# A one-core audio tower: feed-forward tiles taken expert by expert, weights of seven experts split there, and the high half of the second normalisation on GpSimd

## Chip, core and metric

The kernel runs on one core of a Trainium2 chip. The metric is the device time of one launch in microseconds. The profile's engines are PE (TensorE), DVE (VectorE), ACT (ScalarE), POOL (GpSimd) and SP (SyncE, which only issues DMAs here; its queue is SPq in the rows).

## What is computed

64 sequences of 256 frames with 192 features go through three layers:

```python
# token layer: windows of 4 frames, stride 2, so P = 127 positions
A = tanh(x @ W_w.T + W_b + b); scores = A @ V_w.T + V_b
w = softmax(scores[:, idx], -1)
h = einsum('bpl,bplt->bpt', w, x[:, idx]) @ P_w.T + P_b
# attention over z = layernorm(h): 12 heads whose scores come from one latent of rank 64
latent = z @ basis_w.T
h = h + softmax(latent @ head_mats @ latent.T / 8) @ (z @ value_w.T + value_b)   # by head
# feed-forward over z = layernorm(h): 8 experts of 128 units, top 2 of the best 2 groups, and a shared one
h1 = z @ w1.T; h3 = z @ w3.T; y = (silu(h1) * h3) @ w2.T    # for each expert, weighed by its gate
h = h + sum over experts of gate * y + shared expert
```

Each float32 operand of most products is kept as a sum of two float16 numbers: a high half, and a low half that is the value minus the high half.

## The kernel before

The program is one instruction stream for each engine, written out by hand, with semaphores between them. No planner orders anything: the order on each engine is the order of the calls in its `step(it)` function.

**The walk.** Steps 0 to 77 take the 64 sequences through the token layer, the attention, both layer norms and the gate's logits. In step `it` each engine works on many sequences at once, each at another stage, so `first_norm(it - 7)` is the first normalisation of sequence it - 7, and `second_lo(it - 13)` the low half of the second normalisation of sequence it - 13. In full flow a step handles one sequence from end to end in sum, and I call the time from one step to the next on the same engine a round. ACT's tanh (L555) stands once in every round and marks it.

**The second normalisation.** POOL makes the variance and its power (L437, L449) and the shift (L463). ACT then reads the row `res` twice: `second_hi` (L675) writes the float16 half into z2, `second_norm` (L666) writes the float32 value into xn2. POOL's `second_lo` (L492) subtracts one from the other, and PE transposes both halves (`second_transposes`), which ACT's `copy_z2T` (L685) stores into the tile z2T. z2T holds all 64 sequences until the end.

**The splits of the feed-forward weights.** The raw float32 weights of all nine experts (w1, w3, w2; the ninth is the shared one) are loaded into the end of z2T, which the late sequences overwrite. So all of them are split during the walk: POOL makes the high halves in 29 instructions, one in each of the steps 21 to 49 (L524, L529), DVE the low halves in 21 instructions between steps 23 and 47 (L869, L875):

```python
HI_SPLITS = {21 + m: ("w2", m) for m in range(5)}
HI_SPLITS.update({26 + m: ("w3", m) for m in range(12)})
HI_SPLITS.update({38 + m: ("w1", m) for m in range(12)})
```

**The tail.** Then come 144 tiles (n = 0 to 143), each four sequences (508 columns) with one expert. The first 16 are the shared expert for the 16 groups of four sequences, then group by group eight experts. PE takes tiles in pairs: `full_rows` (8 matmuls of 508 columns), `half_rows` (2 of 64 rows for each tile of the pair), `down` (12 matmuls of 192 columns). ACT makes `silus` (L693) and `inner_his` (L704), DVE `inners` (L1032) and `accumulate` (L1044), POOL `inner_los` (L503). All product tiles write the eight PSUM banks, which carry the names of the walk (tok_b, pool_b, lat_b_, s_bank for h1 and h3; q_bank, max_b, ctx_b, turn_b for y), and silu and inner lie in q_a and q_b. The 64-row matmul of w3 reads a copy `zd` of z2T on the other partitions; SP fills its three slots by DMA (`copy_last_block`, L363), one for each of the first 16 tiles and then one for each group. SP also stores each group's result (L375) when its eighth expert is added.

**The queue of the walk.** In each step SP issues ten DMAs: two q_b<-q_lows (L308), one q_b<-max_hlT (L315), one load of windows (L285), one of tokens (L276), one score shift (L292) and four q_a<-q_pair (L300), each behind a wait for its data. PE's `scores(0, ...)` waits for the last of them.

Of the kernel before, what the change touches and what calls it, by code (L numbers as in the profile page):

```python
# [45 lines left out]
NH, R = 12, 64  # L46
# [29 lines left out]
LO_SPLITS = {23 + m: ("w2", m) for m in range(5)}  # L76
LO_SPLITS.update({28 + m + m // 4 * 4: ("w3", m) for m in range(8)})
LO_SPLITS.update({40 + m: ("w1", m) for m in range(8)})
OVERWRITES = {18: (5, 5), 27: (17, 13), 45: (29, 21)}
# [23 lines left out]
def audio_tower(nc, x, x_t, w_tok, b_tok, v_tok, vb_tok, p_tok, attn_w, attn_vb, core, head_res,  # L103
                gate_w, gate_b, w1, w3, w2, eye, out):
    with ExitStack() as ctx:
# [104 lines left out]
        ffn = {"w1": (W1, w1_raw, w1_hi, w1_lo), "w3": (W3, w3_raw, w3_hi, w3_lo)}  # L210

# [14 lines left out]
        for name, width in sizes:  # L226
# [16 lines left out]
            "ffn_hi", "ffn_lo", "zd_in0", "zd_in1", "zd_in2",  # L243
# [26 lines left out]
        def _(sp):  # L270
# [84 lines left out]
            def copy_last_block(k):  # L355

                if k < 2 * NG:
                    g = k % NG
                    if k < NG:
                        sp.wait_ge(s["z2T_copied"], TB * (g + 1))  # L360
                    if k >= 3:
                        sp.wait_ge(s["h3_psum"], k - 2 if k < NG + 3 else NG + E * (k - NG - 2))
                    sp.dma_start(zd[R:128, k % 3, :].rearrange("p (b n) -> p b n", b=TB),  # L363
                                 z2T[0:R, TB * g:TB * g + TB, 1, :]).then_inc(s[f"zd_in{k % 3}"], 16)
# [5 lines left out]
            for k in range(NG + 3):  # L370
                copy_last_block(k)
# [6 lines left out]
            for g in range(NG - 1):  # L378

                sp.wait_ge(s["acc_done"], E * (g + 1) + NG)  # L380
                store(TB * g, TB)
                copy_last_block(NG + 3 + g)
# [7 lines left out]
        def _(pool):  # L390
# [49 lines left out]
            def power_of(n):  # L440

                if both(n):
# [3 lines left out]
                    if n >= LAG + 2:  # L446
                        pool.wait_ge(s["z2_hi"], n - LAG - 1)
                        pool.wait_ge(s["xn2"], n - LAG - 1)
# [37 lines left out]

            def second_lo(n):

                if on(n):
                    pool.wait_ge(s["xn2"], n + 1)  # L490
# [15 lines left out]
            def step(it):  # L506
                second_lo(it - 13)
# [11 lines left out]
                if it in HI_SPLITS:  # L519
                    name, m = HI_SPLITS[it]  # L520
                    pool.wait_ge(s["ffn_scaled"], 1)
                    if name == "w2":
                        part = slice(2 * m, min(2 * m + 2, NE))
                        pool.tensor_scalar(w2_hi[:, part, :], w2_raw[:, part, :], inverse[:, W2:W2 + 1], None,  # L524
                                           ALU.mult).then_inc(s["ffn_hi"], 1)
                    else:
                        (c, raw, hi, lo), tile = ffn[name], m // 4
                        cols = slice(m % 4 * FW // 12, (m % 4 + 1) * FW // 12)
                        pool.tensor_scalar(hi[:, tile, cols], raw[:, tile, cols], inverse[:, c:c + 1], None,  # L529
# [20 lines left out]
        def _(act):  # L550
# [118 lines left out]
            def second_hi(n):  # L669

                if on(n):
                    act.wait_ge(s["shift2"], n + 1)
                    if n >= 2:
                        act.wait_ge(s["z2T_psum"], n - 1)
                    act.activation(z2[:, n % 2, 0:D], res[:, n, :], ACT.Identity, bias=shift[:, (n + LAG) % 2, 1:2],  # L675
                                   scale=rstd[:, (n + LAG) % 2, 1:2]).then_inc(s["z2_hi"], 1)

# [29 lines left out]
            def step(it):  # L707
# [4 lines left out]
                second_hi(it - 12)  # L712
# [3 lines left out]
                second_norm(it - 12)  # L716
# [31 lines left out]

            for n in range(2, NE * NG):
                silus(n, n % 2)  # L750
                inner_his(n, n % 2)


        @block.vector
        def _(dve):
# [106 lines left out]
            def split_lo(name, m):  # L862
# [311 lines left out]
            for g in range(NG):  # L1174
                experts(g, last=(g == NG - 1))
# [376 lines left out]
```

## Time and profile before

| | |
|---|---|
| three runs | 1025.52, 1026.62, 1026.66 us; median 1026.62 |
| the profiled execution | 1025.71 us, span 1023.9 us |
| granted TensorE clock, mean | 0.994 |
| busy: PE, DVE, ACT, POOL | 966.0, 807.9, 692.7, 618.7 us |
| walk in full flow | about 60 to 540 us |
| tail | about 570 us to the end |
| PE, share of the chain that ended last | 60% |

The span is the time from the first to the last instruction; 1.8 us of the execution lie around it. A busy PE is not one at its peak, as the ends of matmuls are modelled. In the walk all four compute engines are busy for most of the time, in the tail PE alone.

### The profile page before, as it was taken

Reading aid. Unit: us, or ns where it says so; the run is one execution under the profiler, and the core shown is the slowest. Engines: PE = TensorE matmul, PEld = TensorE weight load, DVE = VectorE, ACT = ScalarE, POOL = GpSimd, SP = SyncE. Lnnn points to the kernel's source line nnn. Section 1 sums busy time; section 2 is a strip of 40 time slices with the busy share of each in tenths; the row PEclk is TensorE's granted clock in tenths of the full one; section 3 lists DMA queues with packets and bytes.
Section 4 is the critical chain, followed back from the end, with each engine's and each line's share of the span. In section 5 each row is a group of like instructions: output and inputs, shape, how many; then the busy total and the mean of one; then the engine's idle time right before and its main releaser. Section 6 shows DMA issues by size and latency. Waiting matters only on the chain.

```text
span 1023.9 us, 27302 instructions
## 1 busy us (share of the span) xinstructions
PE 966.0 (94%) x8611; PEld 690.7 (67%) x8611; DVE 807.9 (79%) x2576; ACT 692.7 (68%) x1715; POOL 618.7 (60%) x1057
## 2 busy tenths in 40 slices
PE   4599999999999999999998899999999999999997
PEld 3578877778877888888775455656555556556564
DVE  4499888899889988888886598777776777777776
ACT  1279988899989999999997534454444444444543
POOL 3477778888888888777863434444444444444443
PEclk9999999999999999999999899999999999999999
DMA  6556555555555556656533000000000000000001
GB/s 199 183 146 159 149 147 146 144 152 153 149 144 147 146 145 164 153 148 163 142 88 79 14 19 11 20 18 20 18 19 20 19 18 20 19 20 19 19 17 32
DMA packets 82956, 91.81 MB, mean 90 GB/s; under 512 B 28319, under 2 KB 73983, under 8 KB 82559
## 3 DMA queue, kind: packets, MB, share of 16 engines
q1 hardware_dynamic: 82383, 85.64, 32.4%
q10 hardware_dynamic: 432, 4.42, 1.1%
q8 instruction: 72, 1.18, 0.5%
q14 instruction: 69, 0.57, 0.2%
HBM read 43.79 MB, written 6.24 MB: 49 GB/s over the span
## 4 chain that ended last, share of the span: by engine, by line
PE 60%; DVE 17%; issue 8%; POOL 5%; ACT 4%; DMA 3%; SPq 3%; POOLq 0%; DVEq 0%; ACTq 0%
PE tok_b L1181 12%; PE s_bank L1181 9%; PE pool_b L1181 8%; PE max_b L1181 6%; PE lat_b_ L1181 6%; PE q_bank L1181 5%; PE ctx_b L1181 4%; PE turn_b L1181 4%; PE ctx_b L1338 3%; DVE row_max L961 2%; DVE res L1044 2%; DMA q_b<-max_hlT 2%; DVE stats L1009 2%; SPq L300 1%; DMA score<-score 1%
## 5 line engine op out<-in xcount | busy, mean ns | idle before, releaser
L503 POOL TENSOR_TENSOR q_b<-q_b,q_a 128x254 f16<-128x254 f32 x288 | 187.0, 670 | 259.4 <-ACT q_a L704 259.3
L704 ACT ACTIVATE q_a<-q_b 128x254 f16<-128x254 f32 x288 | 115.7, 415 | 111.5 <-DVE q_b L1032 111.5
L961 DVE TENSOR_REDUCE row_max<-max_b 127x4 f32<-127x508 f32 x192 | 131.4, 684 | 35.1 <-PE max_b L1181 33.2
L1181 PE MATMUL tok_b<-w_tok_s,xT 96*128 96x192 f32 (+1 forms) x512 | 121.4, 364 | 21.3 <-DVE score L885 14.3
L649 ACT ACTIVATE stage<-s_bank,exp_scale 127x508 f32<-127x508 f32 x192 | 131.7, 686 | 13.9 <-PE s_bank L1181 12.9
L1032 DVE SCALAR_TENSOR_TENSOR q_b<-lat_b_,inner_scale,q_a 128x254 f32<-128x254 f32 x144 | 62.7, 477 | 90.2 <-ACT q_a L693 90.0
L693 ACT ACTIVATE q_a<-tok_b,power 128x508 f32<-128x508 f32 x72 | 49.2, 683 | 108.6 <-PE tok_b L1181 108.6
L1181 PEld LDWEIGHTS tok_b<-w_tok_s,xT 96*128 96x128 f32 (+1 forms) x512 | 89.0, 206 | 24.4 <-issue 16.9
L405 POOL TENSOR_TENSOR wins<-wins,win_e 127x768 f32<-127x768 f32 x64 | 93.4, 1460 | 19.4 <-issue 11.9
L954 DVE TENSOR_TENSOR q_lows<-q_bank,q_pair 128x254 f16<-128x254 f32 x192 | 79.3, 413 | 4.7 <-ACT q_pair L629 2.1
L629 ACT ACTIVATE q_pair<-q_bank 128x254 f16<-128x254 f32 x192 | 72.5, 378 | 10.2 <-PE q_bank L1181 8.4
L1181 PE MATMUL s_bank<-q_a,lat_a 128*127 128x508 f16 x192 | 74.3, 387 | 4.8 <-DMA q_b<-max_hlT 4.3
L1181 PE MATMUL max_b<-lat_d,q_pair 128*127 128x254 f16 x384 | 76.7, 281 | 1.8 <-ACT q_pair L629 0.9
L1032 DVE SCALAR_TENSOR_TENSOR q_b<-s_bank,inner_scale,q_a 128x254 f32<-128x254 f32 x144 | 62.7, 477 | 17.1 <-PE s_bank L1181 16.7
L1181 PE MATMUL s_bank<-q_b,lat_b 128*127 128x508 f16 x192 | 72.6, 378 | 0.0
L1181 PE MATMUL q_bank<-lat_a,head_hi 128*128 128x127 f16 x384 | 64.2, 220 | 4.6 <-DVE lat_a L935 2.7
L415 POOL TENSOR_TENSOR half<-wins 127x384 f32<-127x384 f32 x64 | 63.6, 994 | 0.6
L1181 PE MATMUL q_bank<-lat_a,head_lo 128*128 128x127 f16 x384 | 63.7, 219 | 0.0
L1181 PE MATMUL tok_b<-z2T,w_hi 128*128 128x508 f16 x216 | 59.8, 385 | 0.0
L1181 PE MATMUL s_bank<-z2T,w_hi 128*128 128x508 f16 x216 | 59.0, 381 | 0.0
L1181 PE MATMUL pool_b<-z2T,w_hi 128*128 128x508 f16 x216 | 58.5, 378 | 0.0
L1181 PE MATMUL lat_b_<-z2T,w_hi 128*128 128x508 f16 x216 | 58.3, 378 | 0.0
(198 smaller groups left out, 3046.8 us busy)
## 6 DMA issues: line engine op xcount, KB each, us to landing
wins<-in_x SPq DMA_DIRECT2D x64, 384.0 KB, 3.3
q_a<-q_pair SPq DMA_DIRECT2D x256, 95.2 KB, 2.2
xT<-in_x_t SPq DMA_DIRECT2D x64, 192.0 KB, 3.7
q_b<-q_lows SPq DMA_DIRECT2D x128, 95.2 KB, 2.2
out<-res SPq DMA_DIRECT2D x15, 336.0 KB, 2.6
z2T<-in_w ACTq DMA_DIRECT2D x2, 1728.0 KB, 7.5
q_pair<-z2T SPq DMA_DIRECT2D x32, 63.5 KB, 2.4
score<-score SPq DMA_DIRECT2D x64, 1.0 KB
```

The costliest lines, as they stand in the source:

```text
L405: pool.tensor_tensor(wins[0:P, n % 2, :, :], wins[0:P, n % 2, :, :], win_e[:, n % 2, :].unsqueeze(2).to_broadcast([P, PL, D]), ALU.mult).t ...
L415: pool.tensor_tensor(half[:], wins[0:P, n % 2, 0:2, :], wins[0:P, n % 2, 2:4, :], ALU.add).then_inc(s["half_done"], 1)
L503: pool.tensor_tensor(inner_lo[:, half_, part], inner[:, half_, part], inner_hi[:, half_, part], ALU.subtract).then_inc(s["inner_lo_done"], 1)
L629: act.activation(q_pair[:, n % 2, u * 2 * P:(u + 1) * 2 * P], q_bank[:, 0:2 * P], ACT.Copy).then_inc(s["q_hi"], 1)
L649: act.activation(probs[:, (NU * n + u) % 4, :], s_bank[0:P, 0:UW], ACT.Exp, scale=exp_scale[0:P, :]).then_inc(s["exp_done"], 1)
L693: act.activation(silu[:, half_, :], banks[half_][:, 0:TB * P], ACT.Silu, scale=power[:, W1:W1 + 1]).then_inc(s["silu_done"], 1)
L704: act.activation(inner_hi[:, half_, part], inner[:, half_, part], ACT.Copy).then_inc(s["inner_hi_done"], 1)
L954: dve.tensor_tensor(q_lows[:, n % 2, cols], q_bank[:, 0:2 * P], q_pair[:, n % 2, cols], ALU.subtract).then_inc(s["q_lo"], 1)
L961: dve.tensor_reduce(row_max[:, n % 2, :].rearrange("p (a q) -> p q a", a=2)[:, 2 * u:2 * u + 2, :], max_bank[0:P, 0:UW].rearrange("p (q a ...
L1032: dve.scalar_tensor_tensor(inner[:, half_, part], banks[2 + half_][:, part], inner_scale[:], silu[:, half_, part], ALU.mult, ALU.mult).the ...
L1181: return pe.matmul(out_, lhsT, rhs, start=start, stop=stop)
L1338: last = pe.matmul(ctx_bank[32 * h:32 * h + HV, u * P:(u + 1) * P], vals[:, n % 2, u * U + h, :], probs[:, (NU * n + u) % 4, h * P:(h + 1) ...
```

## The change

Three things change.

1. **Fewer splits in the walk.** Only the shared expert and expert 0 are split there: six high halves on POOL (steps 21 to 26) and ten low halves on DVE (steps 23 to 32).
2. **The tail goes expert by expert.** After the 16 shared tiles come 16 tiles of expert 0, then 16 of expert 1, and so on. During the 16 tiles of an expert the next one's weights are split: ACT makes three high halves (after tiles 4, 6 and 8 of the 16), DVE five low halves (after tiles 7 to 11). Their raw weights are loaded again by SP, into the tiles wins and xT of the walk, two experts ahead. zd is now copied for each of the 144 tiles, and the stores of 15 groups all fall into the last 16 tiles.
3. **`second_hi` moves from ACT to POOL.** It becomes a copy of xn2 with a cast, at the start of POOL's step, and `second_norm` takes its place in ACT's step.

```diff
-HI_SPLITS = {21 + m: ("w2", m) for m in range(5)}
-HI_SPLITS.update({26 + m: ("w3", m) for m in range(12)})
-HI_SPLITS.update({38 + m: ("w1", m) for m in range(12)})
+EARLY = (E, 0)
+HI_SPLITS = {21 + m: (("w2", "w3", "w1")[m // 2], EARLY[m % 2]) for m in range(6)}
+LO_SPLITS = {23: ("w2", E, 0), 24: ("w2", 0, 0)}
+LO_SPLITS.update({25 + m: (("w3", "w1")[m // 4], EARLY[m // 2 % 2], m % 2) for m in range(8)})
+HI_TILES = {4: "w3", 6: "w1", 8: "w2"}
+LO_TILES = {7: ("w3", 0), 8: ("w3", 1), 9: ("w1", 0), 10: ("w1", 1), 11: ("w2", 0)}
+def tile_of(n):
+    return (n, E) if n < NG else ((n - NG) % NG, (n - NG) // NG)
...
+            def load_expert(e):
+                if e >= 3:
+                    sp.wait_ge(s["ffn_hi"], his(e - 2))
+                    sp.wait_ge(s["ffn_lo"], los(e - 2))
+                for name, src in (("w3", w3), ("w1", w1)):
+                    sp.dma_start(again[name][:, e % 2, :, :],
+                                 src.rearrange("p (a n) -> p a n", a=3)[:, :, e * I:(e + 1) * I]
+                                 ).then_inc(s[f"expert_in{e % 2}"], 16)
+                sp.dma_start(again["w2"][:, e % 2, :], w2[:, e, :]).then_inc(s[f"expert_in{e % 2}"], 16)
...
+            LATE = 5
+            first_last = NG + (E - 1) * NG
+            for n in range(NE * NG + LATE - 1):
+                copy_last_block(n)
+                if n == NG:
+                    sp.wait_ge(s["half_done"], B)
+                    sp.wait_ge(s["tok_psum"], B)
+                    load_expert(1)
+                    load_expert(2)
+                if n > NG and n % NG == 0 and n // NG + 1 < E:
+                    load_expert(n // NG + 1)
+                g = n - first_last - LATE
+                if g >= 0:
+                    sp.wait_ge(s["acc_done"], first_last + g + 1)
+                    store(TB * g, TB)
...
+            def second_hi(n):
+                if on(n):
+                    pool.wait_ge(s["xn2"], n + 1)
+                    if n >= 2:
+                        pool.wait_ge(s["z2T_psum"], n - 1)
+                    pool.tensor_copy(z2[:, n % 2, 0:D], xn2[:, n % 2, :]).then_inc(s["z2_hi"], 1)
...
             def step(it):
+                second_hi(it - 13)
                 second_lo(it - 13)
...
-                second_hi(it - 12)
+                second_norm(it - 12)
                 latent_low_rows(it - 8)
                 latent_high_rows(it - 8)
                 latent_again(it - 8)
-                second_norm(it - 12)
...
             for n in range(2, NE * NG):
                 silus(n, n % 2)
                 inner_his(n, n % 2)
+                if next_expert(n) and n % NG in HI_TILES:
+                    expert_hi(HI_TILES[n % NG], next_expert(n))
...
+            for n in range(NG, NE * NG):
+                g, e = tile_of(n)
+                if n < NE * NG - 1:
+                    inners(n + 1, (n + 1) % 2)
+                accumulate(n, g, e, n % 2)
+                if next_expert(n) and n % NG in LO_TILES:
+                    name, half_ = LO_TILES[n % NG]
+                    expert_lo(name, next_expert(n), half_)
...
             for n in range(2, NE * NG, 2):
+                if n >= 2 * NG and n % NG == 0:
+                    pe.wait_ge(s["ffn_hi"], his(tile_of(n)[1]))
+                    pe.wait_ge(s["ffn_lo"], los(tile_of(n)[1]))
```

`again` names the halves of wins and of xT that take the raw weights; `his(e)` and `los(e)` count the halves that are done once expert e is.

POOL's order in a step of the walk in which the program before splits a piece of w1, from the copy of the latent on. Before:

```order
L485 COPY lat_b<-lat_a 64x127
L405 TENSOR_TENSOR wins<-wins,win_e 127x768
L463 TENSOR_SCALAR shift<-mv,rstd 127x1
L415 TENSOR_TENSOR half<-wins 127x384
L424 TENSOR_TENSOR pooled<-half 127x192
L529 TENSOR_SCALAR w1_hi<-z2T,inverse 128x288
L492 TENSOR_TENSOR z2<-xn2,z2 127x192
L437 TENSOR_TENSOR vpe<-mv,eps 127x2
```

The same place in the changed program:

```order
L529 COPY lat_b<-lat_a 64x127
L450 TENSOR_TENSOR wins<-wins,win_e 127x768
L507 TENSOR_SCALAR shift<-mv,rstd 127x1
L460 TENSOR_TENSOR half<-wins 127x384
L469 TENSOR_TENSOR pooled<-half 127x192
L537 CAST z2<-xn2 127x192
L543 TENSOR_TENSOR z2<-xn2,z2 127x192
L482 TENSOR_TENSOR vpe<-mv,eps 127x2
```

The split has gone, and a cast stands in its place; in the steps that had no split, and in steps 21 to 26, it is one instruction more.

DVE's order in the tail of the changed program, around the seventh and eighth tile of an expert. q_b is the tile inner (`inners`), res the result (`accumulate`), and the rows with w3_lo are new there:

```order
L1095 SCALAR_TENSOR_TENSOR q_b<-lat_b_,inner_scale,q_a 128x254 x2
L1107 SCALAR_TENSOR_TENSOR res<-ctx_b,logits,res 127x192 x2
L1107 SCALAR_TENSOR_TENSOR res<-turn_b,logits,res 127x192 x2
L928 SCALAR_TENSOR_TENSOR w3_lo<-wins,inverse,w3_hi 128x128
L1095 SCALAR_TENSOR_TENSOR q_b<-s_bank,inner_scale,q_a 128x254 x2
L1107 SCALAR_TENSOR_TENSOR res<-q_bank,logits,res 127x192 x2
L1107 SCALAR_TENSOR_TENSOR res<-max_b,logits,res 127x192 x2
L928 SCALAR_TENSOR_TENSOR w3_lo<-wins,inverse,w3_hi 64x128
```

The first low half stands directly ahead of the `inners` of the next tile, which reads s_bank.

## Rows read from the trace of the kernel before

**Rows 1.** The page's first line.
```profile
span 1023.9 us, 27302 instructions
```

**Rows 2.** Busy time by stage: stretch, length, then each engine's busy time (instructions).
```profile
75.45:138.24 62.79, 61.06 (x664) 51.58 (x659) 56.38 (x203) 58.73 (x159) 48.38 (x89) 1.00 0.59 149
155.85:205.23 49.38, 47.70 (x519) 38.72 (x511) 43.46 (x155) 44.22 (x121) 43.18 (x73) 1.00 0.56 146
205.23:253.43 48.20, 47.37 (x534) 39.05 (x523) 43.71 (x156) 44.35 (x122) 42.27 (x73) 1.00 0.58 151
253.43:383.30 129.87, 126.01 (x1368) 103.46 (x1360) 116.00 (x413) 118.11 (x321) 113.00 (x193) 1.00 0.57 147
383.30:428.41 45.11, 45.08 (x498) 38.71 (x494) 39.98 (x150) 43.86 (x122) 36.30 (x67) 1.00 0.61 159
428.41:498.20 69.79, 68.36 (x769) 59.41 (x773) 60.77 (x226) 66.26 (x182) 54.48 (x100) 1.00 0.59 152
626.00:1000.00 374.00, 373.62 (x2685) 221.28 (x2684) 273.09 (x740) 181.78 (x368) 158.97 (x246) 1.00 0.07 19
```

**Rows 3.** Timeline of ACT: start, duration, what; the tanh that marks a round.
```profile
398.35 0.48 ACT L555 ACTIVATE tok_b<-tok_b 128x384 f32<-128x384 f32 x1
405.87 0.47 ACT L555 ACTIVATE tok_b<-tok_b 128x384 f32<-128x384 f32 x1
```

**Rows 4.** Timeline of POOL, a round with a split on POOL and none on DVE.
```profile
261.10 0.34 POOL L472 CAST z<-xn 127x192 f16<-127x192 f32 x1 [0.65 <-ACT xn L590]
261.53 0.55 POOL L478 TENSOR_TENSOR z<-xn,z 127x192 f16<-127x192 f32 x1
...
265.58 1.01 POOL L529 TENSOR_SCALAR w_hi<-z2T,inverse 128x288 f16<-128x288 f32 x1
266.56 0.55 POOL L492 TENSOR_TENSOR z<-xn,z 127x192 f16<-127x192 f32 x1
...
269.50 0.55 POOL L478 TENSOR_TENSOR z<-xn,z 127x192 f16<-127x192 f32 x1
```

**Rows 5.** Timeline of SP's queue, a round without splits.
```profile
460.87 0.65 SPq L292 DMA_DIRECT2D score<-score  x1
461.57 4.45 SPq L300 DMA_DIRECT2D q_a<-q_pair  x4
```

**Rows 6.** The same, a round with splits.
```profile
318.60 0.65 SPq L292 DMA_DIRECT2D score<-score  x1
320.70 2.43 SPq L300 DMA_DIRECT2D q_a<-q_pair  x4
```

**Rows 7.** Groups by line and shape: count, busy us, mean ns, idle before.
```profile
L524 POOL TENSOR_SCALAR w_hi<-z2T,inverse 128x384 f16<-128x384 f32 x4 | 5.0, 1256 | 0.6 <-DVE down_scale L860 0.6
...
L524 POOL TENSOR_SCALAR w_hi<-z2T,inverse 128x192 f16<-128x192 f32 x1 | 0.8, 762 | 0.0
```

**Rows 8.** The same view, ACT's high half and DVE's split.
```profile
L675 ACT ACTIVATE z<-res,shift,rstd 127x192 f16<-127x192 f32 x64 | 35.5, 555 | 1.5 <-POOL shift L463 1.4
...
L875 DVE SCALAR_TENSOR_TENSOR w_lo<-z2T,inverse,w_hi 128x288 f16<-128x288 f32 x8 | 6.1, 757 | 0.0
```

**Rows 9.** One line's durations, min/median/max in ns, first and last start.
```profile
L978 DVE SCALAR_TENSOR_TENSOR max_hl<-row_max,max_hl x64: 151/172/460, 58.2 to 553.1; 127x12 f16<-127x12 f32 x64
```

**Rows 10.** Timeline of the tail: ACT, DVE, POOL and PE in one pair of tiles.
```profile
703.09 0.68 ACT L693 ACTIVATE q_a<-pool_b,power 128x508 f32<-128x508 f32 x1 [0.18 <-PE pool_b L1181]
...
704.03 0.87 DVE L1032 SCALAR_TENSOR_TENSOR q_b<-s_bank,inner_scale,q_a 128x254 f32<-128x254 f32 x2 [0.26 <-PE s_bank L1181]
...
705.04 1.29 POOL L503 TENSOR_TENSOR q_b<-q_b,q_a 128x254 f16<-128x254 f32 x2 [1.14 <-ACT q_a L704]
...
707.11 0.30 PE L1181 MATMUL ctx_b<-w_hi,q_a 128*127 128x192 f16 x1
```

**Rows 11.** DMA issues: count, KB each, median us from issue to landing.
```profile
q_pair<-z2T SPq DMA_DIRECT2D x32, 63.5 KB, 2.4
...
z2T<-in_w ACTq DMA_DIRECT2D x1, 864.0 KB, 4.9
```

More of the change, by code:

```diff
@@ L72, with next_expert, his, los @@
 FFN_MAX, FFN_ROW, FFN_TOP, FFN_ALL, FFN_SCALES = 14, 17, 17, 20, 20
-HI_SPLITS = {21 + m: ("w2", m) for m in range(5)}
-HI_SPLITS.update({26 + m: ("w3", m) for m in range(12)})
-HI_SPLITS.update({38 + m: ("w1", m) for m in range(12)})
[L76 to L79, printed above, removed]
+EARLY = (E, 0)
+HI_SPLITS = {21 + m: (("w2", "w3", "w1")[m // 2], EARLY[m % 2]) for m in range(6)}
+LO_SPLITS = {23: ("w2", E, 0), 24: ("w2", 0, 0)}
+LO_SPLITS.update({25 + m: (("w3", "w1")[m // 4], EARLY[m // 2 % 2], m % 2) for m in range(8)})
+OVERWRITES = {18: (2, 2), 27: (4, 6), 45: (6, 10)}
+HI_TILES = {4: "w3", 6: "w1", 8: "w2"}
+LO_TILES = {7: ("w3", 0), 8: ("w3", 1), 9: ("w1", 0), 10: ("w1", 1), 11: ("w2", 0)}
+def tile_of(n):
+    return (n, E) if n < NG else ((n - NG) % NG, (n - NG) // NG)
+def next_expert(n):
+    e = (n - NG) // NG + 1
+    return e if n >= NG and e < E else None
+def his(e):
+    return 6 + 3 * e
+def los(e):
+    return 10 + 5 * e
 def on(n):
@@ L369, in _ @@
                 sp.wait_ge(s[f"spread{r}"], 16 * 6 * ((B - 1 - r) // RING + 1))
-            for k in range(NG + 3):
-                copy_last_block(k)
             def store(first, count):
@@ L667, in second_norm @@
                                    scale=rstd[:, (n + LAG) % 2, 1:2]).then_inc(s["xn2"], 1)
[L669 to L676, printed above, removed]
             def copy_z2T(n):
@@ L747, in _, with expert_hi @@
             act.activation(logits[:], logits[:], ACT.Tanh, scale=gate_scale[0:P, :]).then_inc(s["gate_tanh"], 1)
+            def expert_hi(name, e):
+                if name == HI_TILES[4]:
+                    act.wait_ge(s[f"expert_in{e % 2}"], 16 * 3 * ((e + 1) // 2))
+                if name == "w2":
+                    act.activation(w2_hi[:, e, :], again["w2"][:, e % 2, :], ACT.Copy,
+                                   scale=inverse[:, W2:W2 + 1]).then_inc(s["ffn_hi"], 1)
+                else:
+                    c, raw, hi, lo = ffn[name]
+                    act.activation(hi[:, :, e * I:(e + 1) * I], again[name][:, e % 2, :, :], ACT.Copy,
+                                   scale=inverse[:, c:c + 1]).then_inc(s["ffn_hi"], 1)
             for n in range(2, NE * NG):
@@ L860, in scale_ffn, with lo_half @@
                 dve.tensor_scalar(down_scale[:], down_scale[:], 4.0, None, ALU.mult).then_inc(s["ffn_scaled"], 1)
[L862 to L866 removed]
+            def lo_half(name, e, half_, raw):
+                c = {"w1": W1, "w3": W3, "w2": W2}[name]
                 if name == "w2":
[L868 to L876 removed]
@@ L1165, in _ @@
                 gate_part(n)
-            def experts(g, last=False):
-                for e in range(E):
-                    n = NG + E * g + e
-                    if not (last and e == E - 1):
-                        inners(n + 1, 1 - e % 2)
-                    accumulate(n, g, e, e % 2)
-            for g in range(NG):
-                experts(g, last=(g == NG - 1))
+            for n in range(NG, NE * NG):
+                g, e = tile_of(n)
+                if n < NE * NG - 1:
[4 more added lines that the diff above has]
+                    expert_lo(name, next_expert(n), half_)
         @block.tensor
@@ L1407, in half_rows @@
                 h1, h3 = (banks[first + n % 2][:, 0:TB * P] for first in (0, 2))
-                k = n if n < NG else NG + g
                 if opens and n >= 2:
```

70 lines of the change are left out of this document (33 added, 37 removed).

## The prediction

> **What bounds the kernel now.** I read the page first: a span of 1023.9 us [rows 1], a walk and a tail with different limits. So I cut the span into stages [rows 2], with borders at ACT's tanh, one in each round of the walk [rows 3]. The tail first: 374.00 us with PE busy for 373.62 us. A pair of tiles has 44 matmuls, so 2685 of them in 374.00 us make 6.13 us for a pair, with no hole. PE is the bound there, and DVE has 273.09 busy us of 374.00, ACT 181.78. Whatever is put onto ACT and DVE in the tail is hidden as long as it makes no matmul late.
>
> In the walk I count the rounds of each stretch in rows 2. Steps 11 to 18, before any split: 8 rounds in 62.79 us, 7.85 each. Steps 21 to 26: 6 in 49.38, 8.23 each. Steps 27 to 32: 6 in 48.20, 8.03 each. Steps 33 to 48: 16 in 129.87, 8.12 each. Then the splits have ended: steps 49 to 54 take 45.11 us, 7.52 each [rows 2, 3], and steps 55 to 63, nine rounds, 69.79 us, 7.75 each. So the 28 rounds with splits take 227.45 us, and would take 210.6 at 7.52 and 217.0 at 7.75. That is what the first part of the change can at most win back.
>
> Three loops lie close together.
> - **PE**: in steps 49 to 54 it is busy for 45.08 of 45.11 us [rows 2]. 7.52 us is PE's own round, and nothing here makes it shorter.
> - **POOL** works in order, and each round it waits 0.65 us for ACT's xn1, which waits for POOL's own shift. With a split and none on DVE its round is 269.50 - 261.53 = 7.97 us [rows 4], which is the round of the whole kernel there. The split takes 266.56 - 265.58 = 0.98 us of it. Without it POOL's loop closes in 6.99 us, under PE's 7.52.
> - **SP's queue**: in a round with splits the four q_a<-q_pair take 2.43 us to issue, and SP stands idle from 319.25 to 320.70 us before them [rows 6]. In a round without splits the same four take 4.45 us, and begin as the issue before them ends [rows 5]: the queue pushes back and is full. This is my reading of why the rounds settle at 7.75 or 7.85 rather than 7.52, except in the six that follow a stretch in which SP had slack.
>
> **The change, part by part.** The sum is against the profiled execution, 1025.7 us, which lies 0.9 us under the median of the three runs (1026.62).
>
> *The cast on POOL.* The same kind of cast on the same shape takes 0.34 us, and the next instruction starts 261.53 - 261.10 = 0.43 us after it [rows 4]. POOL's loop goes from 6.99 to 7.42 us. That is still under 7.52, by only 0.10. Nothing queues behind it for long: `second_lo` and the variance follow, and PE's transpose of z2 comes later. Its wait for xn2 is covered, since ACT makes xn2 in the place of `second_hi`, over 1 us earlier than now.
>
> The row against this part is L978, a small DVE instruction with two SBUF inputs: 151 ns at the least, 172 in the median, 460 at the most, for the same 12 columns [rows 9]. Something beside DVE holds it up, and POOL's instructions are what runs there. The Trainium skill has the rule (SBUF — State Buffer, two separate sides): VectorE and GpSimd share a port pair as an exclusive lock, and "the other fully blocks". By it each new cast can hold up a DVE instruction with two SBUF inputs for up to its own length. I leave that out of the sum and carry it as a rival.
>
> *ACT loses L675*, 0.555 us of each round [rows 8], of which it was busy for 43.86 of 45.11 us without splits [rows 2]. It was nearly full but no loop of its own set the round. Worth 0; bounds 0 and -3 us over the walk (some 0.05 us in each of 64 rounds, a guess at what it takes out of late starts).
>
> *Steps 21 to 26* keep a split each. Two are 192 columns (0.76 us), four 3 x 128 = 384 columns (1.26 us) [rows 7]. POOL sets them: 2 x (7.42 + 0.76) + 4 x (7.42 + 1.26) = 51.1 us against 49.4: **+1.7**. Bounds +0.5 (POOL's own gaps absorb the cast) and +2.6 (0.15 more each for DVE's low halves).
>
> *Steps 27 to 32* have only low halves on DVE, 128 columns against the 288 of 757 ns [rows 8]. I take 0.1 us each over the free round: 6 x 7.85 = 47.1 against 48.2: **-1.1**. Bounds -3.1 and -0.5.
>
> *Steps 33 to 48* are free. I take 7.75, the longer and later of the two stretches without splits, in which SP's slack is used up: 16 x 7.75 = 124.0 against 129.9: **-5.9**. Bounds 7.52 (-9.6) and 7.85 (-4.3).
>
> *Steps 49 to 63* were 114.9 us. Their first six rounds ran at 7.52 on slack that SP no longer has: 15 x 7.75 = 116.3: **+1.4**. Bounds -2.1 and +2.9.
>
> *The tail.* PE's instructions are the same in number and size. ACT gets 21 high halves. 384 columns lie between L675's 0.555 us for 192 and L693's 0.68 us for 508 [rows 8, 10]; I take 0.6. They stand ahead of the `silus` of an odd tile, where ACT is idle for 0.18 us, so that is 0.4 us late; DVE behind it waits 0.26 us for PE anyway, and is then 0.15 us late. The Trainium skill (ScalarE: Activation LUTs, What ACT_TABLE_LOAD costs) gives 186 ns, 93 ns for the scale pointer and 0.833 ns per column, an estimate of 0.60 us, and the sum would be the same. DVE gets 35 low halves, 0.35 to 0.66 us each (between L1032's 0.87 us for two of 254 columns and L875's 757 ns for 288). Those after an odd tile use up the 0.26 us and put `inners` 0.1 to 0.4 us behind. POOL's low half for that tile ends at 706.33 now, and PE reads it at 707.11 [rows 10]: 0.78 us of cover. **0**; bounds 0 and +3 (21 late places of 0.15).
>
> *SP in the tail.* 144 copies of zd instead of 32, each landing 2.4 us after its issue [rows 11]. A slot's earlier reader is done one pair, 6.1 us, before the next, so the copy has 3 us to spare. The two first experts (six DMAs, 980 KB) go out in a piece between two copies; 864 KB landed in 4.9 us [rows 11], so the copy behind them comes about when it is needed. 0; bounds 0 and +2, once. The 15 stores follow each other every 3.06 us, behind adds that are long done. 0. If that cover is gone, each pair of tiles pays directly, as PE has no hole.
>
> *The gate, the first 16 tiles and the drain of the walk* stay as they are: 0.
>
> Sum: +1.7 - 1.1 - 5.9 + 1.4 = -3.9 us, **1021.8 us**.
>
> **The rivals.**
>
> *PE's own round.* If SP's queue is not what makes 7.75, and relieved ACT lets PE run on, all free rounds take 7.52: +1.7 - 3.1 - 9.6 - 2.1 = -13.1, 1012.6 us. For it: six rounds at 7.52 in a row. Against it: 7.85 in steps 11 to 18, with ACT, DVE and POOL doing the same work, and only 0.10 us of room on POOL. 0.20.
>
> *The queue at its slowest.* Free rounds at 7.85, as in steps 11 to 18: +1.7 - 0.5 - 4.3 + 2.9 = -0.2, 1025.5 us, no change. The change would then do nothing but move the wait from POOL to SP. 0.18.
>
> *The cast is on the path (slower).* The cast holds DVE's instructions, or POOL's loop with its new 7.42 us takes over when anything beside it is late. 53 rounds (12 to 20, 27 to 63, 64 to 70) have no split. L978 shows 0.29 us between median and longest [rows 9]; at half the cast's length, 0.17 us a round, they lose 9 us: -3.9 + 9.0 = +5.1, 1030.8 us. It decides from 0.07 us a round on, where it eats the gain. The lock that the skill's SBUF page states, quoted above, would act in this way. For it: 0.10 us of room, and rows 9. Against it: rounds with a whole split of 0.98 us cost only 0.45 us over 7.52 at this place. 0.12.
>
> *The tail loses its cover*: low halves or zd copies late by up to 0.3 us at each of 21 places, +6: 1028 us. Against it: 0.78 us of cover. 0.05.
>
> **How the numbers follow.** The forecast has 0.45. A measurement of this kernel can tell about 0.2%, 2 us, from no change. The forecast's own bounds run from about -8 to -1, so 0.42 of its 0.45 is faster; with PE's own round that is 0.62. Same: 0.18 and a little of the forecast, 0.20. Slower: 0.12, 0.05 and rounding, 0.18. The range goes from the first rival's 1013 to 1029, and leaves out the upper half of the slower rival.
>
> **What would show it.** Rounds of steps 33 to 48 near 7.75, with PE idle for the q_b<-max_hlT DMA and SP issuing without a hole, show the queue as the bound; rounds of 7.52 with PE full show the first rival. In steps 23 to 26 rounds near 8.7 with POOL full. POOL's loop without a split at 7.42. The tail at 6.12 us for a pair, PE without holes at the new ACT and DVE rows. I am wrong if DVE's instructions around the cast grow, if POOL never waits for anything but xn1 while rounds are over 7.6, or if the tail's pairs differ from 6.12.

## The result, and the profile after

The changed kernel takes **1020.94 us** in the median of 8 runs (1017.65 to 1023.33), the kernel before 1026.64 in 8 runs beside it: a ratio of 0.994, 95% interval 0.9925 to 0.9955. Its profiled execution took 1018.38 us, with a span of 1016.6 us at a mean granted clock of 0.994, against 1023.9 [rows 1]. When the same kernel was timed again (e9 below) the ratio was 0.9959, 0.9941 to 0.9976. The forecast was 1021.8 us, a gain of 3.9 us; the profiled pair shows 7.3.

The busy time by stage in the profile after, cut at the same rounds as [rows 2] (stretch, length, busy time of each engine, granted clock, DMA share, GB/s; the last row is a piece of the tail):

```profile
75.33:138.92 63.59, 61.10 (x665) 51.58 (x661) 55.97 (x203) 56.84 (x152) 50.78 (x97) 1.00 0.58 148
155.98:206.60 50.62, 48.49 (x516) 38.56 (x510) 42.72 (x154) 42.81 (x116) 43.67 (x78) 1.00 0.56 143
206.60:253.86 47.26, 46.34 (x516) 38.73 (x513) 42.80 (x157) 43.11 (x116) 38.12 (x73) 1.00 0.60 152
253.86:375.92 122.06, 120.25 (x1364) 105.11 (x1361) 105.25 (x401) 113.71 (x306) 101.40 (x193) 1.00 0.61 157
375.92:491.46 115.54, 113.16 (x1279) 98.69 (x1283) 99.33 (x376) 106.93 (x287) 95.09 (x181) 1.00 0.60 154
619.13:1000.00 380.87, 380.48 (x2733) 225.27 (x2732) 286.89 (x785) 192.12 (x394) 161.62 (x250) 1.00 0.17 39
```

Against the kernel before: steps 21 to 26 are 1.24 us longer, 27 to 32 are 0.94 shorter, 33 to 48 are 7.81 shorter, 49 to 63 are 0.64 longer, and steps 11 to 18 are 0.80 longer. The tail has PE busy for 380.48 of 380.87 us, as before, with 21 high halves more on ACT and 35 low halves more on DVE under it. So steps 33 to 48 carry the gain.

Two pairs of ACT's tanh marks in the timeline after, one in steps 21 to 26 and one behind them, answer to [rows 3]:

```profile
172.77 0.48 ACT L606 ACTIVATE tok_b<-tok_b 128x384 f32<-128x384 f32 x1
181.40 0.48 ACT L606 ACTIVATE tok_b<-tok_b 128x384 f32<-128x384 f32 x1
...
253.86 0.47 ACT L606 ACTIVATE tok_b<-tok_b 128x384 f32<-128x384 f32 x1
261.24 0.48 ACT L606 ACTIVATE tok_b<-tok_b 128x384 f32<-128x384 f32 x1
```

A round with a split of 384 columns takes 8.63 us; the forecast had 8.68 (7.42 + 1.26). But the free round takes **7.38 us**, and I had called 7.52 PE's own round. Take the split of 1.25 us out of 8.63 and POOL's loop closes in 7.38 as well.

Where do the 0.14 us by which the shortest round shrinks come from? First PE's chain of waits, in the profile before and then after, at the same place of a short round (start, us, what):

```profile
418.38 0.23 PE q_bank L1181 x4
418.60 0.15 PE lat_b_ L1272
418.75 0.43 PE s_bank L1181 x2
```

```profile
388.33 0.23 PE q_bank L1243 x4
388.56 0.06 PE lat_b_ L1334
388.61 0.43 PE s_bank L1243 x2
```

The transpose of max_hl (L1272, now L1334) takes 0.09 us longer before, since it waits for DVE: in steps 49 to 54 before, it starts 0.15 us behind the end of DVE's low half of max_hl each time, and in the after-profile's rounds of 7.37 to 7.43 us 0.31 to 0.37 us behind it, right after PE's own work. That is 0.09 of the 0.14 us; the rest is not located. The timelines of DVE and POOL there, before and then after:

```profile
417.93 0.46 DVE L978 SCALAR_TENSOR_TENSOR max_hl<-row_max,max_hl 127x12 f16<-127x12 f32 x1
...
417.81 0.55 POOL L492 TENSOR_TENSOR z<-xn,z 127x192 f16<-127x192 f32 x1 [0.21 <-ACT xn L666]
```

```profile
387.90 0.15 DVE L1041 SCALAR_TENSOR_TENSOR max_hl<-row_max,max_hl 127x12 f16<-127x12 f32 x1
...
387.50 0.34 POOL L537 CAST z<-xn 127x192 f16<-127x192 f32 x1
387.93 0.55 POOL L543 TENSOR_TENSOR z<-xn,z 127x192 f16<-127x192 f32 x1
```

Before, POOL's low half starts 0.12 us ahead of DVE's low half of max_hl, and DVE's 12 columns take 0.46 us: they end as POOL's instruction does. After, the cast has pushed POOL's low half to 0.03 us behind DVE's instruction, which takes 0.15 us. That is the lock on the port pair of DVE and POOL, which I had carried as the slower rival. The Trainium skill states this (SBUF — State Buffer, Who interferes with whom): "Issue order, not op shape, decides who blocks". By that rule, the trace agrees: the same two shapes differ by 0.31 us with the order of their starts. Over the whole walk, one line's durations (minimum/median/maximum in ns, and who waited), after, answering to [rows 9]:

```profile
L1041 DVE SCALAR_TENSOR_TENSOR max_hl<-row_max,max_hl x64: 152/154/537, 58.1 to 545.3; 127x12 f16<-127x12 f32 x64
...
  PE lat_b_ L1334: 3.5, 20
```

PE waited 9.0 us in 34 places for it before, and 3.5 us in 20 places now. None of these places lies in steps 49 to 63 before or 33 to 63 after: there PE is late by up to 0.2 us without an idle gap that the list would count, and only the chain shows it. I call a half of max_hl held when it takes over 0.3 us. The low half was held in 29 rounds before and in 6 after, max_hl's high half (now L1034) in 8 before and 20 after, so the collisions did not all go.

SP's queue in one of the rounds of 7.4 us, after (start, duration, what), against [rows 5]:

```profile
383.41 0.65 SPq L317 DMA_DIRECT2D score<-score  x1
385.17 2.42 SPq L325 DMA_DIRECT2D q_a<-q_pair  x4
```

The four issues take 2.42 us, and SP stood idle for 1.1 us ahead of them, as in [rows 6]. So here the queue has slack; it is not full in every free round, as I had read it.

### The profile page after: what moved, and what is told of

It is laid out like the page before. It is cut to its first block, busy times and chain, and to the rows that moved or that the text cites. A ratio compares the mean times of both kernels' runs of the same rounds, so it can differ in the third digit from the quotient of the medians.

```text
span 1016.6 us, 27344 instructions
## 1 busy us (share of the span) xinstructions
PE 960.0 (94%) x8611; PEld 692.4 (68%) x8611; DVE 802.0 (79%) x2600; ACT 684.1 (67%) x1672; POOL 614.3 (60%) x1098
## 4 chain that ended last, share of the span: by engine, by line
PE 63%; DVE 12%; POOL 8%; issue 6%; DMA 4%; ACT 3%; SPq 3%; POOLq 0%; DVEq 0%; ACTq 0%
PE tok_b L1243 13%; PE s_bank L1243 10%; PE pool_b L1243 8%; PE max_b L1243 7%; PE lat_b_ L1243 6%; PE q_bank L1243 5%; PE ctx_b L1243 4%; PE turn_b L1243 4%; PE ctx_b L1400 2%; DMA q_b<-max_hlT 2%; DVE res L1107 2%; SPq L325 2%; POOL wins L450 2%; POOL rstd L493 2%; DMA score<-score 1%
```

## The experiments

Twelve runs follow, in three sets of four, all on one chip; three of them repeat a kernel. Each was timed beside the kernel before (medians 1027.72, 1024.90 and 1029.65 us in the three sets). That median alone moves by 4.7 us, so I compare ratios, and times only within one set.

| kernel | us | ratio to before, 95% | steps 21–26 | 27–32 | 33–48 | 49–63 |
|---|---|---|---|---|---|---|
| before (profile above) | | | 49.38 | 48.20 | 129.87 | 114.90 |
| changed | 1020.94 | 0.9940 [0.9925, 0.9955] | 50.62 | 47.26 | 122.06 | 115.54 |
| e1, cast back on ACT | 1021.31 | 0.9923 [0.9896, 0.9949] | 48.45 | 47.16 | 124.71 | 114.77 |
| e2, e1 and a spacer | 1023.81 | 0.9962 [0.9944, 0.9980] | 50.53 | 47.56 | 124.51 | 115.89 |
| e3, before and the cast | 1036.47 | 1.0082 [1.0054, 1.0110] | 51.64 | 50.76 | 135.47 | 114.25 |
| e4, thin loads | 1008.47 | 0.9806 [0.9783, 0.9828] | 50.60 | 47.25 | 119.81 | 112.26 |
| e5, e1 and a swap on DVE | 1016.32 | 0.9918 [0.9888, 0.9947] | 48.52 | 47.62 | 123.46 | 113.80 |
| e6, walk's high halves on ACT | 1014.77 | 0.9906 [0.9877, 0.9936] | 49.81 | 47.14 | 123.80 | 113.49 |
| e7, e6, low halves moved | 1014.98 | 0.9897 [0.9850, 0.9943] | 47.73 | 45.07 | 121.88 | 113.54 |
| e8, tail low halves twice | 1017.90 | 0.9930 [0.9905, 0.9955] | 50.63 | 47.25 | 124.24 | 113.48 |
| e9, changed again | 1025.57 | 0.9959 [0.9941, 0.9976] | 50.51 | 47.16 | 124.83 | 116.51 |
| e10, e1 again | 1021.62 | 0.9930 [0.9910, 0.9950] | 48.44 | 47.33 | 123.97 | 117.06 |
| e11, e7 again | 1022.34 | 0.9929 [0.9907, 0.9952] | 47.31 | 45.14 | 124.06 | 115.36 |
| e12, windows from ACT | 1189.63 | 1.1560 [1.1535, 1.1586] | 64.50 | 64.02 | 170.10 | 163.03 |

The stages are those of each profiled execution, cut at ACT's tanh.

**e1, the cast back on ACT**: only the splits move.

```diff
             def step(it):
-                second_hi(it - 13)
                 second_lo(it - 13)
...
-                second_norm(it - 12)
+                second_hi(it - 12)
                 latent_low_rows(it - 8)
                 latent_high_rows(it - 8)
                 latent_again(it - 8)
+                second_norm(it - 12)
...
```

> The changed kernel with the high half of the second normalisation back on ACT; splits and tail as changed. The changed kernel's shortest rounds of the walk last 7.38 us, those of the kernel before 7.52. Port theory: ahead of the low half of z2 (POOL, two SBUF inputs) there is no cast any more, so it starts before DVE's low half of max_hl and holds it up: that instruction takes 0.46 us again instead of 0.15, and the shortest rounds 7.52. ACT theory (ACT's lost 0.555 us made the difference): 7.52 as well. Neither: 7.38. The four rounds with a 384-column split fall from 8.64 to 8.2-8.25 us, as POOL's loop has one instruction less. In sum: +0.13 in some 35 free rounds, -0.4 in five: +1 to +3 us over the changed kernel (1020.9), so 1021 to 1024.

1021.31 us. Steps 21 to 26 give back 2.2 us, as POOL's loop in steps 22 to 25 is 8.20 to 8.21 us and not 8.64. The shortest free round is 7.51 again, not 7.38, and steps 33 to 48 lose 2.65. The low half of max_hl takes 0.45 us in those short rounds, as in steps 49 to 54 before. So the splits alone carry the gain over before, and in this profile the cast gives and takes about the same.

**e2, a spacer**: e1, and on POOL a cast of the same size ahead of the low half, written to the place that the low half then overwrites.

```diff
                     pool.wait_ge(s["z2_hi"], n + 1)
+                    pool.tensor_copy(z2[:, n % 2, D:2 * D], xn2[:, n % 2, :]).then_inc(s["spare"], 1)
+                    pool.wait_ge(s["spare"], n + 1)
```

> e1 plus a cast of the same size on POOL ahead of the low half of z2, whose output is overwritten by that low half. ACT keeps both its activations, so it is not relieved; POOL does what it does in the changed kernel. Port theory: the low half starts after DVE's low half of max_hl, that takes 0.15 us, and the shortest rounds last 7.38 us although ACT has as much work as in the kernel before. ACT theory: shortest rounds stay 7.52. Rounds with a 384-column split at 8.64 under both. Time: port theory 1020 to 1023, ACT theory 1023 to 1026.

Neither round came: the shortest was 7.62 us, although the low half of max_hl fell to 0.23 us in the median. (The time, 1023.81 us, lies in the ACT theory's range, but not by its mechanism.) ACT, which still makes both halves, delivers xn2 later; POOL waits 0.2 us for it and then has the spacer as well. The chain of waits of e2 shows the loop through both engines:

```profile
415.78 0.45 ACT xn L712
416.28 0.35 POOL z L537
416.63 0.07 issue
416.70 0.09 POOL z L539
...
418.28 0.28 POOL shift L501
```

So with a cast on POOL and ACT still full a loop through both sets the round, and e2 leaves open what makes 7.52. It also shows why the low half takes 0.23 us and not 0.15: the cast itself holds it. DVE and POOL there:

```profile
416.41 0.23 DVE L1046 SCALAR_TENSOR_TENSOR max_hl<-row_max,max_hl 127x12 f16<-127x12 f32 x1
...
416.28 0.34 POOL L537 CAST z<-xn 127x192 f16<-127x192 f32 x1 [0.20 <-ACT xn L712]
```

In 32 of the 64 rounds of e2 the low half starts 0.13 to 0.14 us behind this cast, takes 0.22 to 0.23 us, and ends 0.02 to 0.03 us behind the cast's end.

**e3, the cast alone**: the kernel before, with its second_hi moved to POOL as in the change, and all 29 splits in the walk.

```diff
             def step(it):
+                second_hi(it - 13)
                 second_lo(it - 13)
...
-                second_hi(it - 12)
+                second_norm(it - 12)
```

> The kernel before with only the high half of the second normalisation moved to POOL; all 29 splits stay in the walk and the tail stays group by group. POOL's loop closes in 7.38 us plus the split. Split rounds: 7.38 + 0.98 = 8.36 with 288 columns (before 7.97 to 8.07), 8.64 with 384 (before 8.2). 24 x 0.32 + 4 x 0.42 = +9.4 us; free rounds after step 49 the same or 1 us less. So 1034 to 1037 by this loop, slower than before. Rival (the cast hides in POOL's waits): 1025 to 1027.

1036.47 us, inside its range. With a split in each of the rounds 33 to 48, POOL sets them, and each grows from 8.12 to 8.47 us; the stretch without splits is 0.65 us shorter, with rounds of 7.37 us in it. The cast pays only where POOL has lost its splits.

**e4, thin loads**: from the third sequence on the loads of windows and tokens bring 8 partitions, and the rest of the input is stale.

```diff
-                    sp.dma_start(wins[:, n % 2, :, :].rearrange("p l d -> p (l d)"),
-                                 windows(x)[n, :, :]).then_inc(s[f"wins_in{n % 2}"], 16)
+                    k = P + 1 if n < 2 else 8
+                    sp.dma_start(wins[0:k, n % 2, :, :].rearrange("p l d -> p (l d)"),
+                                 windows(x)[n, 0:k, :]).then_inc(s[f"wins_in{n % 2}"], 16)
...
```

> The changed kernel, but from the third sequence on the loads of tokens and of windows bring only 8 partitions each, so it computes on stale data: the same number of DMAs and the same issue order on SP, about half the bytes of a round. Queue theory (free rounds are 7.63 us on average rather than 7.38 because SP's queue pushes back): no issue over 0.8 us, every free round at 7.38, steps 33 to 48 in 118.1 us instead of 122.1, 49 to 63 in 110.7 instead of 115.5, steps 11 to 18 near 60: 9 to 13 us less than the changed kernel, 1008 to 1012. Rival (the long rounds come from the engines' own loops): within 2 us of 1021.

1008.47 us, in the range; but steps 33 to 48 took 119.81 us, not 118.1, 49 to 63 took 112.26, not 110.7, and 11 to 18 took 61.6, not 60. Issues of SP over 0.8 us fell from 55 to 18 between steps 11 and 63, and PE has no hole left (stretch, length, PE, PEld, DVE, ACT, POOL):

```profile
249.48:369.29 119.81, 119.77 (x1364) 104.87 (x1361) 104.46 (x401) 113.38 (x305) 101.22 (x193) 1.00 0.40 87
369.29:481.55 112.26, 112.11 (x1279) 98.43 (x1283) 97.47 (x376) 106.29 (x287) 94.96 (x181) 1.00 0.39 87
```

With thin loads the 31 rounds 33 to 63 fall into three kinds, by the durations of max_hl's two halves on DVE: 22 rounds in which neither is held take 7.37 to 7.43 us; 7 in which the low half takes over 0.4 us take 7.67 to 7.69; 2 in which the high half takes over 0.3 us take 7.85 and 7.86. So the traffic of the loads and the held halves of max_hl are two separate losses. Whether that traffic acts through SP's queue or slows the transfers of every queue, e4 can't tell, since it takes bytes from both. A held high half in the profile after, DVE and then POOL:

```profile
401.78 0.58 DVE L1034 TENSOR_SCALAR max_hl<-row_max 127x12 f16<-127x12 f32 x1
...
401.75 0.59 POOL L469 TENSOR_TENSOR pooled<-half 127x192 f32<-127x192 f32 x1
```

DVE starts 0.03 us behind POOL and loses 0.4 us; that round takes 7.86 us.

**e5, a swap on DVE**: e1, with ACT still full and no cast on POOL, and the low half of max_hl ahead of the statistics.

```diff
-                second_stats(it - 11)
                 max_lo(it - 9)
+                second_stats(it - 11)
```

> e1 (the high half of z2 back on ACT) with two independent DVE instructions of the walk exchanged: the low half of max_hl now stands ahead of the statistics of the second norm, 0.3 us earlier. ACT and POOL keep their work and order. Port theory: the low half of max_hl starts before POOL's low half of z2 and takes 0.15 us instead of 0.46; PE no longer waits at the transpose of max_hl, and the shortest rounds are 7.38 to 7.42 us instead of 7.52, though ACT is as full as in the kernel before. ACT theory: shortest rounds stay at 7.52. Time: e1's 1021.3 less 2 to 4 us by the port theory, e1's by the other.

The shortest rounds are 7.36 to 7.43 us, though ACT is as full as in e1. A free round of e1 and one of e5, by ACT's tanh:

```profile
257.72 0.48 ACT L599 ACTIVATE tok_b<-tok_b 128x384 f32<-128x384 f32 x1
265.24 0.48 ACT L599 ACTIVATE tok_b<-tok_b 128x384 f32<-128x384 f32 x1
```

```profile
252.37 0.48 ACT L599 ACTIVATE tok_b<-tok_b 128x384 f32<-128x384 f32 x1
259.73 0.47 ACT L599 ACTIVATE tok_b<-tok_b 128x384 f32<-128x384 f32 x1
```

With PE's transpose starting 0.15 us behind the low half in the rounds of 7.52, this shows that the lateness of max_hl's low half makes 7.52, and that neither ACT's relief nor POOL's cast is needed to remove it. It does not separate the port from the place: in e5's rounds of up to 7.43 us the low half ends 0.58 to 0.64 us before PE's transpose starts, so PE would not have waited there for a held one (0.28 us longer) either. That POOL is what makes the low half late before rests on where the held ones start and end. One line's durations in e1 and then in e5:

```profile
L1044 DVE SCALAR_TENSOR_TENSOR max_hl<-row_max,max_hl x64: 152/406/460, 58.1 to 544.5; 127x12 f16<-127x12 f32 x64
...
  PE lat_b_ L1337: 5.7, 22
```

```profile
L1044 DVE SCALAR_TENSOR_TENSOR max_hl<-row_max,max_hl x64: 170/172/518, 59.2 to 544.1; 127x12 f16<-127x12 f32 x64
...
  PE lat_b_ L1337: 0.4, 1
```

(PE's listed waits, 5.7 us in 22 places and then 0.4 us in one, lie outside steps 33 to 63.) The whole kernel gained nothing that can be told: the ratio is 0.9918 against e1's 0.9923, where 2 to 4 us less was expected. Steps 33 to 48 are 1.25 us shorter, since rounds of 7.9 to 8.9 us remain; in three rounds of 8.22 to 8.24 us between 33 and 63 both halves of max_hl are held.

**e6, the walk's high halves on ACT**: the changed kernel, POOL free of splits.

```diff
-                        pool.tensor_scalar(hi[:, :, cols], raw[:, :, cols], inverse[:, c:c + 1], None,
+                        act.activation(hi[:, :, cols], raw[:, :, cols], ACT.Copy,
+                                       scale=inverse[:, c:c + 1]).then_inc(s["ffn_hi"], 1)
...
```

> The changed kernel with the six high halves that are left in the walk (steps 21 to 26) made on ACT at the end of its step instead of on POOL. If POOL's loop (7.38 us and the split) sets the rounds of 8.16 and 8.64 us, they fall to what ACT, DVE and PE allow: ACT gets 0.60 us, about what it lost with L675, so 7.5 to 7.9. Steps 21 to 26 in 46 to 47.5 us instead of 50.6: 3 to 4.5 us less than the changed kernel, 1016.5 to 1018. Rival (ACT's 0.6 us lie on the path through xn1 and xn2 with their full length): steps 21 to 26 at 8.0 each, 48 us, 1018 to 1019.

A miss: 49.81 us where 46 to 47.5 was expected. Where DVE makes a low half (steps 23 to 26) the rounds stay at 8.4 us and more, so POOL is not their only bound. The time of the whole kernel fell by about as much as expected (ratio 0.9906 against 0.9940, 3.4 us), but only 0.8 us of that lies in the six edited rounds, so it does not bear the expectation out.

**e7, low halves moved**: e6, with DVE's low half of a weight ahead of the first row maximum of the next sequence.

```diff
                 first_mean(it - 6)
+                if it in LO_SPLITS:
+                    split_lo(*LO_SPLITS[it])
                 maxima(0, it - 8)
...
```

> e6 with the ten low halves of the walk at another place of DVE's step: ahead of the first row maximum, where DVE waits 0.51 us for PE, instead of at the step's end. In the changed kernel the rounds of steps 27 to 31 take 7.87 us and DVE's low half (0.6 us) stands in the chain of waits there. If the wait hides it, these rounds fall to 7.4 to 7.6: steps 27 to 32 in 45 to 46 us instead of 47.3, another 1 to 3 us less than e6, 1014 to 1017. Rival (the chain only moves): same as e6.

Steps 21 to 26 fall to 47.73 us and 27 to 32 to 45.07, 7.51 a round, so DVE's low half was a bound of both stretches. The median of the whole kernel did not follow (1014.98 us against 1014.77 in e6, where 1 to 3 us less was expected); the four runs of e7 spread from 1009.82 to 1017.96. The same low halves are also faster in the new place, with the same columns and operands: in the changed kernel each starts 0.54 to 0.67 us behind the start of POOL's `half` (0.99 us) and ends 0.15 to 0.22 us behind its end, and in e7 they run beside POOL's `shift` of one column alone. Groups by line and shape, after and then e7:

```profile
L928 DVE SCALAR_TENSOR_TENSOR w_lo<-z2T,inverse,w_hi 128x128 f16<-128x128 f32 x4 | 2.4, 602 | 0.0
L928 DVE SCALAR_TENSOR_TENSOR w_lo<-z2T,inverse,w_hi 64x128 f16<-64x128 f32 x4 | 2.2, 543 | 0.1
```

```profile
L928 DVE SCALAR_TENSOR_TENSOR w_lo<-z2T,inverse,w_hi 64x128 f16<-64x128 f32 x4 | 1.3, 332 | 0.1
L928 DVE SCALAR_TENSOR_TENSOR w_lo<-z2T,inverse,w_hi 128x128 f16<-128x128 f32 x4 | 1.3, 322 | 0.0
```

**e8, the tail's low halves twice**: each of the 35 on DVE has a twin into a scratch tile.

```diff
+                    dve.scalar_tensor_tensor(dot[:, half_, 0:I], again[name][:, e % 2][:, src, :],
+                                             inverse[:, 0:1], hi[:, src, e * I:(e + 1) * I],
+                                             ALU.mult, ALU.subtract)
...
                 lo_half(name, e, half_, again[name][:, e % 2])
```

> The changed kernel with each of the tail's 35 low halves on DVE preceded by a second instruction of the same kind and size that writes a scratch tile. The prediction gave the tail 0.78 us of cover at the odd tiles, of which 0.36 to 0.43 us of low half less DVE's 0.26 us of waiting use up 0.1 to 0.2. Cover theory: with 0.36 to 0.43 us more the pairs still last 6.12 us and the tail from tile 2 on 443.2 us; time as the changed kernel, 1019 to 1023. Rival (no cover left): 21 places by 0.35 us, the tail 7 us longer.

From the first silu to the last pair the tail takes 443.26 us, against 443.22 in the changed kernel. The cover holds with twice DVE's load; ACT's high halves were not doubled.

**The last set** runs three kernels again side by side, and one new one.

> The changed kernel again, unaltered, beside the next three on one chip. Both theories: about 1020 us, ratio 0.9925 to 0.9955.

> The change without the cast on GpSimd, again. If moving the splits carries nearly all of the gain and the cast pays for itself no more than it costs (less ACT, shorter rounds of 7.37 us in sequences 33 to 48, but 8.64 instead of 8.20 us each in 22 to 25): within 2 us of the changed kernel on the same chip. If the cast carries a gain of its own: 3 to 5 us above the changed kernel.

> High halves of the walk on ACT, low halves on DVE ahead of the first row maximum, again. If its shorter stages 21 to 26 and 27 to 32 (2.9 and 2.2 us less than in the changed kernel) are the edit's and not this run's: 4 to 6 us below the changed kernel on the same chip. If they were the run's: within 2 us of it.

The changed kernel came to 1025.57 us, e10 to 1021.62, e11 to 1022.34. That is a miss for e9: its ratio, 0.9959, lies just above the 0.9925 to 0.9955 expected, and the gain is 4.1 us there. The two medians of the gain are 5.7 and 4.1 us, both above the forecast's 3.9. The kernel without the cast is 4.0 us *below* the changed one, so the second outcome expected of e10 is excluded, and the first missed by 2 us on the other side. Of these, 2.1 us are steps 21 to 26; the 2.65 us that the cast had given in steps 33 to 48 did not come again (124.83 against 123.97). e11 is 3.2 us below the changed kernel, of an expected 4 to 6. Its stages 21 to 32 come again, 92.45 us against 97.67, and are the edit's; the whole kernel shows 3.2 of these 5.2 us. (e11's profile is of its fastest run, 1012.96 us, 9.4 us below its median, so its other stages say little.) The intervals of e9 and of the other two overlap by about 0.001, so the order of the three is likely, not shown.

**e12, the windows from ACT**: e7, with the window loads on ACT's queue.

```diff
-                if it >= 8:
-                    load_frames(it - 6)
...
                 copy_z2T(it - 13)
+                if it >= 6 and on(it - 4):
+                    n = it - 4
+                    act.wait_ge(s["half_done"], n - 1)
+                    act.dma_start(wins[:, n % 2, :, :].rearrange("p l d -> p (l d)"),
+                                  windows(x)[n, :, :]).then_inc(s[f"wins_in{n % 2}"], 16)
```

> The kernel just above, with the loads of the windows (384 KB each) issued by ACT at the end of its step, not by SP. If SP's long issues are the queue's own (what stands ahead of it on the same engine), SP's round shrinks, the rounds of 7.7 us and more that hang on late transfers go, and it is 2 to 5 us below the kernel above. If an issue is held back by the traffic on all queues, ACT, which works 7.1 of 7.4 us, is held 0.6 to 1.2 us each round: rounds of 7.9 to 8.3 us, 20 to 40 us above it.

Both theories missed: 1189.63 us, rounds over 10 us. The chain of waits:

```profile
389.77 0.05 POOL wins L448
...
395.05 0.28 POOL shift L498
395.32 0.03 issue
395.35 0.04 ACT xn L627
...
396.26 3.52 DMA wins<-in_x
...
399.91 0.05 POOL wins L448
```

ACT reaches the load only behind xn, which waits for POOL's shift; POOL waits for the load. What was a load ahead of time became a link of the loop: 3.5 us of transfer and 6.5 of work on the two engines make 10.1 us. My place for it was wrong, and the question of the queue stays open: SP's issues over 0.8 us fell from 60 in e11 to 15, but the slower rounds would also do that. All 62 issues on ACT took 0.33 us.

## Why the prediction was right or wrong

The direction and the size came, by the part that was forecast to bring them: the rounds that lose POOL's splits. Inside the sum not every term was right for its reason. The cast was forecast to cost nothing where no split stands, and the model of the free round behind that was wrong.

- **Steps 21 to 26**, +1.7: measured +1.2, and +1.1 in e9. Right in mechanism and size: POOL full, 8.64 us a round against 8.68, and 0.43 us of it the cast (e1: 8.20 to 8.21).
- **Steps 27 to 32**, -1.1: measured -0.9 and -1.0. The size was right, the working not. With DVE's low half out of the way, in e7, a round there takes not 7.75 us but 7.51; at the end of the step the low half cost some 0.36 us, not 0.1. Two errors cancelled, which was luck.
- **Steps 33 to 48**, -5.9: measured -7.8, and -5.0 in e9. That POOL's splits set these rounds was right (e1, e3). The 7.75 that I took as a uniform round was wrong in kind: the mean of 7.63 is made of rounds of 7.38, of 7.6 to 7.9 where a half of max_hl is held at the port, and of up to 9.2 (three of the 31 rounds 33 to 63 are over 8 us; with thin loads, in e4, none is). That their mean comes near 7.75 was luck.
- **Steps 49 to 63**, +1.4: measured +0.6, and +1.6 in e9. e4 shows the traffic of the loads as the cause of the longest rounds.
- **"7.52 us is PE's own round, and nothing here makes it shorter"** is the step that failed. PE was busy for 45.08 of 45.11 us [rows 2], but its transpose of max_hl took 0.15 us in the chain where it now takes 0.06: a busy row can hold a wait. e5 takes 7.52 to 7.36 with nothing but a swap on DVE, and e3 has rounds of 7.37 with nothing but the cast moved. Here my margin for the cast, 7.42 against 7.52, was no margin either: POOL's loop and PE's round now both lie at 7.38.
- **The port**, left out of the sum and carried as the slower rival. The lock acts (0.46 or 0.54 us in place of 0.15), and the cast alone can hold DVE (e2), but where it stands it mostly removed a collision on the low half. I asked whether a new POOL instruction would hold up DVE; I should have asked which POOL instruction stands ahead of DVE's now, and where the cast moves it.
- **The cast is on the path** (slower): true in rounds with a split, by e3 and e1. The rounds without one did not grow by it: the shortest shrank from 7.51 to 7.38 us.
- **ACT's relief worth 0**: right by itself, as e5 reaches 7.36 with ACT full; but once the cast is on POOL the relief is needed, as e2's 7.62 us shows. By e1 and e10 the cast and the relief together are worth nothing, or cost up to 4 us.
- **PE's own round everywhere** (1012.6 us) and **the queue at its slowest** (1025.5): the truth lies between. In e4, with thin loads, the time is 1008.47 us.
- **The tail**, 0: measured +0.2 us, and the cover for DVE's low halves is shown by e8. ACT's high half of 384 columns took 600 ns (0.6 forecast), DVE's low halves 345 to 433 ns (0.35 to 0.66). The rows, with the copies and loads of SP:

```profile
L799 ACT ACTIVATE w_hi<-wins,inverse 128x384 f16<-128x384 f32 x14 | 8.4, 600 | 0.0
L928 DVE SCALAR_TENSOR_TENSOR w_lo<-wins,inverse,w_hi 128x128 f16<-128x128 f32 x14 | 5.1, 368 | 0.0
...
L928 DVE SCALAR_TENSOR_TENSOR w_lo<-xT,inverse,w_hi 128x192 f16<-128x192 f32 x7 | 3.0, 433 | 0.0
```

```profile
q_pair<-z2T SPq DMA_DIRECT2D x144, 63.5 KB, 2.3
...
wins<-in_w SPq DMA_DIRECT2D x14, 192.0 KB, 3.0
```

- **Steps 11 to 18, 19 and 20, and the drain of the walk**, 0: +0.8, -0.6 and -0.9 us. Together they make -0.7 us; no run isolates them.

Steps 33 to 48 and 49 to 63 also differ by 1 to 3 us between two profiles of one kernel (122.06 and 124.83, 115.54 and 116.51), with the rounds of over 8 us. A single profile can't price an edit of that size there.

## What to carry to other kernels

An engine without idle time in the profile isn't shown to be the bound: look in its chain of waits for a piece that is longer than the same instruction elsewhere, and at the feeder's duration. Before adding or removing a GpSimd instruction next to a short DVE instruction on the critical path, write down which of the two starts first, since here a shift of 0.15 us changed that DVE instruction by 0.3 us, and the shortest round by 0.14. And price the parts of a change apart: here moving the splits made the gain, and the cast beside it made none that holds.

## What the runs showed of the hardware

A DVE instruction of 12 columns takes 0.15 us, or up to 0.58 us when a POOL instruction started shortly before it. In the profile after, 26 of the 128 instructions on max_hl take over 0.3 us; each started 0.03 to 0.59 us behind an instruction of POOL and ended 0.02 to 0.03 us behind its end. POOL's instruction need not have two inputs, as the cast of e2 holds DVE too. But not every one holds it: 24 low halves of max_hl that started 0.36 us or more behind one of POOL's splits (TENSOR_SCALAR) in the profile before took 0.15 to 0.24 us beside it. DVE's instruction need not have two inputs either: the TENSOR_SCALAR on one SBUF input was held as well (0.58 us). The Trainium skill (SBUF — State Buffer, Who interferes with whom) lists `tensor_scalar` among the operations that can take the shared pair; the trace agrees.
